# Decoder layer on one core: a head that starts on two tiles and one weight, and cross-attention's first batch prepared inside self-attention's last part

**Profile.** How to read it: one execution, slowest core, us unless ns; L and a number is a source line. 1 busy time by engine, 2 the same in 40 slices (tenths; PEclk the granted TensorE clock), 3 DMA queues, 4 the chain that set the end, 5 groups by cost and what they waited for, 6 DMA issues and landing times. The chain is left out here.

```text
span 842.3 us, 13146 instructions
## 1 busy us (share of the span) xinstructions
PE 769.8 (91%) x4460; PEld 573.6 (68%) x4468; DVE 600.8 (71%) x1388; ACT 441.2 (52%) x926; POOL 361.0 (43%) x295
## 2 busy tenths in 40 slices
PE   2599999999999999999999996798997879999998
PEld 2366676676776776766766555575664768888887
DVE  4779778698697797796885856678688655455554
ACT  3477556576576575675764544255556432222221
POOL 6055545555455455555454657258764130000000
PEclk9799999999999999999999995799998789999999
DMA  4331412402303214114023118100000000000000
GB/s 153 87 91 32 136 40 68 120 20 80 106 20 105 81 31 134 44 42 145 21 68 116 26 50 215 75 1 1 1 0 1 0 1 2 13 1 13 10 4 13
DMA packets 49714, 45.65 MB, mean 54 GB/s; under 512 B 14816, under 2 KB 46816, under 8 KB 49520
## 3 DMA queue, kind: packets, MB, share of 16 engines
q1 hardware_dynamic: 49648, 44.81, 18.8%
HBM read 18.58 MB, written 9.44 MB: 33 GB/s over the span
## 5 line engine op out<-in xcount | busy, mean ns | idle before, releaser
L347 POOL TENSOR_TENSOR p_sum<-p_sum,probs 128x512 f32<-128x512 f32 x128 | 163.8, 1280 | 178.3 <-ACT probs L391 175.2
L452 DVE TENSOR_REDUCE neg_max<-scores 128x1 fp32r<-128x512 f32 x256 | 170.6, 682 | 27.1 <-PE scores L610 26.0
L391 ACT ACTIVATE probs<-scoresT 128x512 f32<-128x512 f32 x256 | 147.7, 598 | 38.7 <-PE scoresT L652 34.9
L410 ACT ACTIVATE q_lo<-out_and_sum 1x128 fp32r<-1x128 f32 x256 | 68.4, 267 | 123.7 <-PE out_and_sum L617 121.5
L628 PE MATMUL out_and_sum<-probs,vals_self 128*64 128x256 f32 x1024 | 124.6, 385 | 0.0
L648 PE MATMUL scoresT<-qk 128*128 128x512 f32 x256 | 110.1, 430 | 0.1
L610 PE MATMUL scores<-qk 128*128 128x512 f32 x256 | 104.5, 409 | 4.2 <-DVE neg_max L452 3.8
L652 PE MATMUL scoresT<-q_lo,keys_ones 128*128 128x512 f32 x256 | 103.1, 403 | 5.2 <-ACT q_lo L410 5.2
L1336 DVE TENSOR_TENSOR hidden<-gate,u 128x512 f32<-128x512 f32 x72 | 49.4, 687 | 79.5 <-ACT gate L1311 79.5
L344 POOL TENSOR_TENSOR p_sum<-probs 128x512 f32<-128x512 f32 x64 | 81.9, 1280 | 56.3 <-ACT probs L391 54.5
L1311 ACT ACTIVATE gate<-g 128x512 f32<-128x512 f32 x72 | 42.9, 597 | 118.5 <-PE u L1427 118.5
(11 more groups left out here) (229 smaller groups left out, 1442.2 us busy)
## 6 DMA issues: line engine op xcount, KB each, us to landing
qk<-qk SPq DMA_DIRECT2D x128, 64.0 KB, 2.0
vals_across<-staged_vals SPq DMA_DIRECT2D x16, 512.0 KB, 3.0
keys_ones<-qk SPq DMA_DIRECT2D x128, 64.0 KB, 2.0
vals_self<-vals_across SPq DMA_DIRECT2D x64, 128.0 KB, 2.9
ctx_rep<-in_ctxT SPq DMA_DIRECT2D x4, 616.0 KB, 7.9
up<-in_up SPq DMA_DIRECT2D x2, 1024.0 KB, 6.7
x_res<-in_x SPq DMA_DIRECT2D x4, 256.0 KB, 3.7
down<-in_down SPq DMA_DIRECT2D x1, 1024.0 KB, 8.8
```

The lines of the kernel that those rows point to most:

```text
L347: pool.tensor_tensor(total, total, probs[:, ml % PB, :], ALU.add)\
L391: act.activation(probs[:, ml % PB, :], st[:, ml % 2, :], ACT.Exp, scale=DH ** -0.5).then_inc(p_ready, 1)
L410: last = act.activation(row[:, b * P:(b + 1) * P], ov[GT * b:GT * b + 1, (gl + 1) % 2, 0:P], ACT.Copy)
L452: dve.tensor_reduce(neg_max[:, ml // KB % 4, ml % KB * GT:ml % KB * GT + 1], sc[:, ml % 2, :], AX.X, ALU.max, negate=True).then_inc(max_re ...
```

**Old kernel.**

| quantity | value |
|---|---|
| median of three runs | 844.66 us |
| the profiled execution: its own time / its span | 844.13 us / 842.3 us |
| TensorE matmul (PE) busy | 769.8 us (91%) |
| TensorE weight load (PEld) busy | 573.6 us (68%) |
| VectorE (DVE) busy | 600.8 us (71%) |
| ScalarE (ACT) busy | 441.2 us (52%) |
| GpSimd (POOL) busy | 361.0 us (43%) |
| DMA, share of 16 engines' span | 18.8% on the main queue |
| mean granted TensorE clock | 0.959 of full speed |

**Task.**

```python
x = x + attn(layernorm(x), wq, wk, wv, wo)
x = x + xattn(layernorm(x), ctx, ctx, Wq, bq, Wk, bk, Wv, bv, Wo, bo, raw_thresholds)
x = x + ffn(layernorm(x), ...)

def attn(x, wq, wk, wv, wo):
    q, k, v = ((x @ w.T).reshape(4, 16, 512, 64) for w in (wq, wk, wv))
    return (softmax(q @ k.T * 64 ** -0.5) @ v).reshape(4, 512, 1024) @ wo.T

def xattn(query, key, value, ...):
    q, k, v = (query @ Wq.T + bq, key @ Wk.T + bk, value @ Wv.T + bv)    # split in 16 heads of 8
    s = q @ k.T / sqrt(8)
    s = where(s <= softplus(raw_thresholds), -1e9, s)
    return (softmax(s) @ v) @ Wo.T + bo
```

**Change tried.** In the head, the first DMA issues are the first quarter of x, then wq, the identity and wk, and only then the rest of x. Tiles 0 and 1 are normalized alone; the statistics of the other 14 follow behind the low half of the first weights on VectorE, and their inverse roots behind ("rest", 0). Part 0's value projections come later in the order of the start.

In the last part of self-attention every engine has a second list of work, by step (`ahead_of_cross`): loads of cross-attention's weights, thresholds, keys and their expansion per head, batch 0's normalized tokens, queries, values and maxima, and the first 128 tokens of the last output projection. Statistics of 12 tiles move to part 6 (from its step 20 on). The thresholds come from the host already repeated per row, where a series of small matmuls spread them before. Cross-attention's block then keeps only the late statistics of two tiles, in its first chunks. Some of its tensors lie over tensors of self-attention whose last use is part 6. The expert weights' buffers lie there too.

```diff
-EAGER = (0, 1, 4, 5)
+EAGER = (0, 1, 4)
 LOW_QUERIES = [0, 1, 4, 5, 6, 7, 2, 3]
-START = [("v", 0), ("v", 1), ("s", 0), ("q", 6), ("s", 1), ("q", 7), ("s", 2), ("q", 2), ("s", 3), ("q", 3), ("turn", 0),
-         ("s", 4), ("v", 2), ("s", 5), ("st", 0), ("v", 3), ("s", 6), ("st", 1), ("s", 7), ("s", 8), ("st", 2), ("turn", 1)]
+START = [("q", 5), ("q", 6), ("s", 0), ("s", 1), ("q", 7), ("v", 0), ("s", 2), ("s", 3), ("v", 1), ("turn", 0), ("q", 2), ("q", 3),
+         ("rest", 0), ("s", 4), ("v", 2), ("s", 5), ("st", 0), ("v", 3), ("s", 6), ("st", 1), ("s", 7), ("s", 8), ("st", 2),
+         ("turn", 1)]
...
+            sp.dma_start(x[:, 0:4, :], t["x_in"][:, 0:4, :]).then_inc(x_first, 16)
+            sp.dma_start(w_raw[:, 0], t["wqT_in"]).then_inc(w_loaded[0], 16)
+            sp.dma_start(ident[:], t["ident_in"]).then_inc(ident_loaded, 16)
+            sp.dma_start(w_raw[:, 1], t["wkT_in"]).then_inc(w_loaded[1], 16)
+            for q in range(1, 4):
                 sp.dma_start(x[:, 4 * q:4 * q + 4, :], t["x_in"][:, 4 * q:4 * q + 4, :]).then_inc(x_loaded, 16)
-            sp.dma_start(ident[:], t["ident_in"]).then_inc(w_loaded, 16)
-            sp.dma_start(w_raw[:, 0], t["wqT_in"]).then_inc(w_loaded, 16)
-            sp.dma_start(w_raw[:, 1], t["wkT_in"]).then_inc(w_loaded, 16)
...
-            sp.wait_ge(job_full, jobs_before(PARTS - 1))
-            for name in EARLY:
-                source = t["bo_in"].partition_broadcast(P) if name == "bo" else t[f"{name}_in"]
-                sp.dma_start(t[name], source).then_inc(t["early_loaded"], 16)
+                if part == PARTS - 1 and gl == 2:
+                    sp.wait_ge(ov_full, LAST)
+                    for name in EARLY_FIRST:
+                        sp.dma_start(t[name], t[f"{name}_in"]).then_inc(t["early_loaded"], 16)
+                if part == PARTS - 1 and gl == 3:
+                    for name in EARLY_REST:
+                        source = t["bo_in"].partition_broadcast(P) if name == "bo" else t[f"{name}_in"]
+                        sp.dma_start(t[name], source).then_inc(t["early_rest"], 16)
+                if part == PARTS - 1 and gl == 4:
+                    spread_context(sp, t, 0)
+                if part == PARTS - 1 and gl == 5:
+                    sp.dma_start(t["ctx_rep"][:, 1, :], t["head_row_in"]).then_inc(t["head_row_loaded"], 16)
+                if part == PARTS - 1 and gl == 7:
+                    sp.wait_ge(t["head_row_ready"], 1)
+                    spread_context(sp, t, 1)
...
+            def ahead_of_cross(k):
+                if k == 1:
+                    pool.wait_ge(ov_full, LAST)
+                    for s in range(2):
+                        pool.memset(t["vals_lo"][:, s, 0:HX, HD:D].bitcast(F32), 0.0)
+                        pool.memset(t["vals_lo"][:, s, HX:XC, 0:HD].bitcast(F32), 0.0).then_inc(t["zeros_ready"], 1)
+                elif k == 5:
+                    for n in range(2):
+                        pool.wait_ge(vals_written[n], PARTS * 16)
+                    pool.memset(t["neg_maxT"][:].bitcast(F32), 0.0).then_inc(t["rows_cleared"], 1)
+                elif k in (13, 15):
+                    pool.wait_ge(k_hi_ready, 1)
+                    expand_keys(pool, t, 0, (k - 13) // 2)
+                elif k in (17, 19):
+                    pool.wait_ge(k_split, 1)
+                    expand_keys(pool, t, 0, (k - 13) // 2)
+                elif k in (29, 30):
+                    expand_keys(pool, t, 1, k - 29)
+                elif k == 31:
+                    for i in range(len(V_CHUNKS)):
+                        values_low(pool, t, 0, i)
+                    expand_keys(pool, t, 1, 2)
+                    expand_keys(pool, t, 1, 3)
...
+            def ahead_of_cross(k):
+                if k == 4:
+                    act.wait_ge(thr_least, 1)
+                    act.activation(t["thr_work"][:, 2, :], t["thr_work"][:, 1, :], ACT.Exp).then_inc(thr_step, 1)
+                elif k == 6:
+                    act.wait_ge(thr_step, 1)
+                    act.activation(t["thr_work"][:, 3, :], t["thr_work"][:, 2, :], ACT.Ln, bias=1.0).then_inc(thr_step, 1)
+                    root(act, t["work2"], root_wanted, root_ready, EARLY_TILES, 3)
+                elif k == 11:
+                    act.wait_ge(k_ready, 1)
+                    act.activation(t["k_hi"][:], t["k_all"][:], ACT.Copy).then_inc(k_hi_ready, 1)
+                elif k == 12:
+                    act.wait_ge(t["early_rest"], 16 * len(EARLY_REST))
+                    act.activation(t["xwq_hi"][:], t["xwqT"], ACT.Copy).then_inc(xw_hi_ready, 1)
+                elif k == 13:
+                    act.activation(t["ident_b"][:], ident[:], ACT.Copy)
+                    own_heads(0)
+                elif k == 14:
+                    act.wait_ge(xt_full, 1)
+                    act.activation(t["xnT2_hi"][:], pj[:, 1, :], ACT.Copy).then_inc(xt_hi_ready, 1)
+                elif k == 16:
+                    act.wait_ge(q_full, 1)
+                    act.activation(t["q2_hi"][:, 0, :], pj[:, 0, :], ACT.Identity, bias=t["xbias"][:, 0:1]).then_inc(t["q2_hi_ready"], 1)
+                elif k == 17:
+                    own_heads(1)
+                elif k == 20:
+                    act.wait_ge(t["head_row_loaded"], 16)
+                    act.activation(t["head_row_r"][:], t["ctx_rep"][:, 1, :], ACT.Copy).then_inc(t["head_row_ready"], 1)
+                elif k in (25, 26, 27):
+                    act.wait_ge(val_read, k - 24)
+                    values_high(act, t, 0, k - 25)
...
+            weights_high(0)
+            first(("xt", 0))
+            for n in range(1, len(WEIGHT_PIECES)):
+                weights_high(n)
+            act.wait_ge(wv_loaded, 32)
+            act.activation(wv_hi[:], wvT[:], ACT.Copy).then_inc(wv_hi_ready, 1)
+            for i in range(PAIRS):
+                first(("qk", i))
+                if i == 2:
+                    root(act, work, root_wanted, root_ready, OTHER_TILES, 2)
...
-            dve.wait_ge(x_loaded, 64)
-            statistics(dve, chain, x, stats, moments, rstd, work, root_wanted, root_ready)
+            work_t = t["thr_work"]
+            dve.wait_ge(thr_loaded, 16)
+            chain.link(dve.tensor_scalar(work_t[:, 0, :], t["thr"], -1.0, None, ALU.mult))
+            chain.wait()
+            dve.tensor_tensor(work_t[:, 1, :], t["thr"], work_t[:, 0, :], ALU.min).then_inc(thr_least, 1)
+            dve.wait_ge(x_first, 16)
+            means(dve, chain, x, stats, moments, range(PT // P))
+            inverse_roots(dve, chain, moments, rstd, work, root_wanted, root_ready, FIRST_TILES)
 
...
+                elif k == 13:
+                    chain.wait()
+                    normalize_batch(dve, 0, x, t["moments2"], t["rstd2"], t["xn2"], t["xn2_ready"])
+                elif k == 14:
+                    dve.wait_ge(k_ready, 1)
+                    dve.wait_ge(k_hi_ready, 1)
+                    dve.tensor_tensor(t["k_lo"][:], t["k_all"][:], t["k_hi"][:].bitcast(F32), ALU.subtract).then_inc(k_split, 1)
+                    dve.wait_ge(xw_hi_ready, 1)
+                    dve.tensor_tensor(t["xwq_lo"][:], t["xwqT"], t["xwq_hi"][:].bitcast(F32), ALU.subtract).then_inc(xw_ready, 1)
+                elif k == 15:
+                    dve.wait_ge(xt_hi_ready, 1)
+                    dve.tensor_tensor(t["xnT2_lo"][:], pj[:, 1, :], t["xnT2_hi"][:].bitcast(F32),
+                                      ALU.subtract).then_inc(xt_ready, 1)
+                elif k == 17:
+                    dve.wait_ge(t["q2_hi_ready"], 1)
+                    dve.scalar_tensor_tensor(out=t["q2_lo"][:, 0, :], in0=pj[:, 0, :], scalar=t["xbias"][:, 0:1],
+                                             in1=t["q2_hi"][:, 0, :].bitcast(F32), op0=ALU.add, op1=ALU.subtract).then_inc(cut_read, 1)
+                elif k == 28:
+                    dve.wait_ge(row_full, 1)
+                    dve.wait_ge(t["rows_cleared"], 1)
+                    dve.tensor_copy(t["neg_maxT"][0:XH, 0, :], pj[0:XH, 0, :])
+                elif k == 29:
+                    normalize_batch(dve, 1, x, t["moments2"], t["rstd2"], t["xn2"], t["xn2_ready"])
+                for n in cuts_of(k - 1):
+                    i, heads = cuts[n]
+                    dve.wait_ge(cut_full, n + 1)
+                    dve.tensor_reduce(t["neg_max2"][:, i, heads.start:heads.stop],
+                                      pj[:, (n + 1) % 2, 0:len(heads) * XK].rearrange("p (h k) -> p h k", k=XK),
+                                      AX.X, ALU.max, negate=True).then_inc(cut_read, 1)
+                if k in (24, 25, 26):
+                    i = k - 24
+                    dve.wait_ge(val_full, i + 1)
+                    c = 0
+                    for r, js, _ in v_pieces(i):
+                        n = js.stop - js.start
+                        last = dve.tensor_tensor(t["vals2"][0:r, js], value_bank(i)[0:r, c * HD:(c + n) * HD]
```

(122 more changed lines are left out.)

379 lines of the change are left out of this document (202 added, 177 removed).

**Predicted.** It took serial order in the head and between the layers, and no engine's capacity, to bound the kernel: 844.7 - 5 (head) - 29 (gap) - 2 (first chunks) + 10 (part 7) = 818.7, say 819 us; 8 times in 10 between 812 and 831 us.

**After the run.** Run time went down by 1.2%.

The changed kernel takes 831.83 us (median of four runs, 830.62 to 834.94) against 843.22 us for the kernel before on the same chip. The ratio is 0.9875, with a 95% interval of 0.9855 to 0.9895. That is a gain of 1.3%, where 3.0% was forecast (819 us, counted from 844.66 us), and the time lies just above the stated range.

The account below looks back on a forecast made before the run.

Parts of the forecast that it names:

- The gap between the layers: From self-attention's last product to cross-attention's first score matmul: mostly half-clock setup leaves, half the output projection and an add remain; 29 us gained.
- The first chunks at full clock: First chunks of cross-attention, at half clock before: 2 us gained if the shorter gap keeps the clock up.
- The head: Kernel start: first projection near 10 us instead of 16.25, part given back by other tiles' statistics and a table load; about 5 us gained.
- The stretch of part 7: Last part of self-attention: moved matmuls (3.3 and about 4.5 us), table loads and waits (some 2 us) lengthen it by 10 us.
- a way to the other side: Part 7: inserted waits drop TensorE to half clock for some 30 us of matmul work, time near 850 us; slower: 0.03.
- Parts 0 to 6: Self-attention before its last part: the statistics moved into part 6 cost at most 1 us.

**Why the prediction was wrong in its size.**

The kernel became faster because 27.7 us of serial set-up between self-attention and cross-attention left the path (32.57 us before, 4.87 us after). It gained 11.9 us of span and not the 26 us that the terms forecast, above all because part 7, the last of the eight parts of self-attention, into which that set-up was moved, grew by 20.3 us and not by 10. Windows over the whole of part 7 (stretch, length, busy PE PEld DVE ACT POOL with counts, clock, DMA share, GB/s): the kernel before, the changed kernel, and the changed kernel with VectorE's normalization of four tiles spread over four steps and its context sum made three steps earlier.
```profile
453.91:502.31 48.40, 46.59 (x285) 28.70 (x285) 29.55 (x83) 24.07 (x53) 28.09 (x22) 1.00 0.17 47
451.85:520.56 68.71, 59.70 (x337) 38.42 (x336) 47.05 (x101) 32.06 (x72) 38.12 (x34) 0.90 0.24 60
450.35:510.63 60.28, 53.63 (x337) 35.47 (x336) 47.08 (x100) 31.95 (x72) 38.48 (x34) 1.00 0.27 68
```
The third holds the same 337 matmuls as the second, at full clock. So the 20.31 us can be taken apart: 7.04 us are added matmuls at full clock (53.63 against 46.59 us busy), 6.07 us are the same matmuls at the lower clock (59.70 against 53.63 us), and 7.20 us are time in which TensorE stood idle (9.01 against 1.81 us).

**The gap between the layers (forecast: 29 us gained).** Right in the main: 27.7 us. The 1.3 us that lack are GpSimd's: it ends the expansion of batch 1's keys 1.28 us after the last add (524.82 against 523.54 us), and the next block starts only then.

**The first chunks at full clock (forecast: 2 us gained, if the shorter gap keeps the clock up).** The size came out, by luck. Windows over the 5 us from the first score matmul of cross-attention: the kernel before, the changed kernel, and the changed kernel with the normalization spread alone.
```profile
534.88:539.88 5.00, 5.00 (x21) 4.48 (x22) 1.91 (x4) 1.88 (x2) 0.00 (x0) 0.58 0.00 0
525.43:530.43 5.00, 5.00 (x32) 4.39 (x33) 3.58 (x11) 3.74 (x6) 0.00 (x0) 1.00 0.96 206
519.58:524.58 5.00, 5.00 (x24) 4.48 (x25) 2.90 (x9) 3.08 (x4) 0.00 (x0) 0.66 0.94 206
```
In the changed kernel's trace GpSimd's first operation on the exponentials starts 5.57 us after that matmul, against 7.48 us before, so 1.9 of the 2.45 us gained up to the end are there. But of the seven profiles with the new order, five show a clock of 0.63 to 0.68 in these 5 us, behind the same gap (4.87 to 4.91 us), and the same operation comes 7.10 to 8.19 us after the matmul. The shorter gap does not keep the clock up each time; what decides it stays open.

**The head (forecast: 5 us gained).** Mis-sized: 2.4 us. The first projection did start 5.6 us earlier. I followed the path only that far, and said that VectorE's other statistics would take a part back. They did, and so did one thing not foreseen: ScalarE first waits 3.33 us for the load of the output weights, which shares a semaphore with the value weights. In the seven profiles of kernels with the new head this wait took 2.12 to 3.33 us, and the first product came between 49.89 and 52.12 us, so 2.4 us is the least gain among them and 4.6 us the most; of the old head there is one profile, 54.50 us.

**The stretch of part 7 (forecast: 10 us lost).** This is the step that failed. It priced the moved work by its own durations (7.8 us of matmuls) and gave table loads and "waits in the fixed order" 2 us, because VectorE, ScalarE and GpSimd had room on average; half clock in part 7 was not in the sum at all. Measured: 20.31 us. One edit takes out a good part of it. With the normalization spread over four steps and the context sum three steps earlier, the same work took 8.43 us less in the third and fourth of the part's eight groups of 32 tokens (16.85 against 25.28 us), and the kernel took 826.54 us, ratio 0.9800 (0.9757 to 0.9842). So some 8.4 of the 20.3 us are waits and the clock behind them, and of these 2.4 us are TensorE idle and 6.0 us its matmuls at the lower clock. There remain 11.9 us (60.28 against 48.40 us for the part): 7.0 us of added matmuls, and 4.8 us more idle time of TensorE. Of the matmuls, 1.95 us are the half of the output projection that was moved in (16 matmuls), which I had taken out of the gap and not put into the part. That the remainder lies near the 10 us of the forecast is partly luck: the other matmuls came out at about 5 us and not 7.8, and the waits at 4.8 us and not 2.

The two costly waits have one form. TensorE's inserted matmul of a step needs something that VectorE makes at the end of the step before, and behind that matmul, in the same queue, stand the scores that all other engines need. In the changed kernel TensorE stood still 3.40 us for the normalized tiles, with ScalarE and GpSimd waiting for it in turn. The table loads of ScalarE also held TensorE in the third group (1.32 and 0.63 us). Taking them out alone did not shorten it: TensorE stood still for 2.31 us at the context sum instead, and the group stayed at 12.37 us. Average room says nothing about this. What counted here is how much of the making was left in the step just before its use.

The clock is the larger share of what that edit gave back, and I had it only as a way to the other side. It was not as bad as there (some 30 us at half clock for 30 us lost), but 1 - 0.72 and 1 - 0.74 of the two groups' length, doubled, is 6.9 and 6.7 us at half clock. When the wait of 3.40 us was filled with 14 idle matmuls the clock stayed at 1.00 and the fourth group took 10.14 us, though VectorE came as late as ever; unfilled it had taken 12.91 us in the changed kernel and 11.53 us with the table loads left out, so 2.8 and 1.4 us for the clock alone. The Trainium skill says in "TensorE: Matmul & The Clock Gate", under "What's actually happening", that the gate is set by how busy the array has been recently. By that rule, the traces agree in the main: the clock fell behind waits of 3.40 us and of 1.32 and 0.63 us, it did not where matmuls filled the first of these, and in part 7 before, without such waits, it was at 1.00 throughout. They do not show a fall behind every such wait.

Why VectorE was late has a cause of its own, argued from the traces and not tried alone. Rows of the kernel before, with GpSimd idle, and then of the changed kernel:
```profile
503.58 0.17 DVE L94 TENSOR_TENSOR early<-early 128x14 f32<-128x14 f32 x1
504.21 2.14 DVE L111 TENSOR_SCALAR xn<-x_res,early 128x128 f32<-128x128 f32 x8
```
```profile
479.95 1.28 POOL L380 TENSOR_TENSOR p_sum<-p_sum,probs 128x512 f32<-128x512 f32 x1 [3.91 <-ACT probs L456]
480.31 0.96 DVE L703 TENSOR_TENSOR early<-early 128x14 f32<-128x14 f32 x1
```
The normalization took 2.44 us for four tiles (0.61 on average) while GpSimd worked from 481.19 to 483.63 us; before, eight tiles took 2.14 us (0.27 each). An operation on 128 x 14 elements took 0.17 us before, and 0.96 us at 480.31 us, ending 0.04 us after a GpSimd sum that had begun before it. "SBUF — State Buffer" in the Trainium skill, under "Who interferes with whom", says that the second of two such operations on the port that VectorE and GpSimd share waits until the first is finished. By that, these rows agree. My forecast took VectorE's prices as they are alone.

**Parts 0 to 6 (forecast: at most 1 us lost).** Right: 0.3 us.

What stays open is when a short wait drops the clock. The same wait of 2.3 us for the context sum was followed by half clock in one kernel's execution and by full clock in another's, and the table loads' waits by half clock in three and by full clock in one. Each kernel has one trace, so how often this happens is not known, and the 8.4 us above have an uncertain share that is chance. The medians bound it: the ratio is 0.9875 (0.9855 to 0.9895) for the changed kernel and 0.9800 (0.9757 to 0.9842) with both edits of VectorE's work, on another chip. The two intervals lie apart, and the ratios differ by 0.0075, some 6.3 us of 843, so a good part of the 8.4 us is not chance.

**What to carry to other kernels.**

Before work is moved into a loop that runs in a fixed order, count for each inserted wait the steps between maker and user, on the engine that paces the loop first; room on average pays for the work and not for a wait with no lead. Make inputs of TensorE's extra matmuls some steps ahead, or in small pieces: in the profiles this was worth 8.4 of the 20.3 us here, with no work taken away, and some 5 to 6 us in the medians. Count what the clock adds behind each wait: here it was more than the waits themselves. When one wait is removed and nothing changes, look for the next wait in the same stretch before the idea is dropped.

**What the hardware showed unexpectedly.**

- TensorE spent 6.9, 6.7, 3.3 and 3.4 us at half clock in groups of part 7 with waits of 0.6 to 3.4 us, by length times 1 - clock, doubled (12.37 us at 0.72, 12.91 at 0.74, 10.43 at 0.84, 9.94 at 0.83). One group's code, the same in both kernels, took 12.37 us in one trace and 10.43 us in another for it.
- The first 5 us of cross-attention ran at clock 1.00 in two of seven traces and at 0.63 to 0.68 in five, behind the same gap of 4.9 us.
- Small VectorE operations (128 x 14 and 128 x 10 elements) beside GpSimd's sums took up to 1.25 us, where 128 x 14 elements took 0.17 us alone. In the changed kernel's part 7 such operations, of 0.57, 0.82, 0.96 and 1.18 us, each ended 0.02 to 0.04 us after a GpSimd sum.
- The stretch from the last product to the end took 309.8 us in one profile and 314.5 us in another, with the same instructions; the clock was the difference seen (1.00, 0.66 and 0.83 against 0.91, 0.50 and 0.70 in three windows of 20 us). For edits of 2 to 4 us, landmarks inside the trace told more than the medians.
